# Recurrence layer: the running maximum is scanned as a distance from the next key, and GpSimd subtracts neighbouring input columns for the key products

## The diff under test

The scan now holds the distance of the maximum from the next key rather than the maximum: its input is the step from one key to the next, less the decay, and it takes the maximum with zero first and adds the step second. `top_carry` and `top_gap` are gone from VectorE. The steps come from TensorE, which multiplies the key weights with differences of neighbouring columns of `xn`; GpSimd makes those differences in two buffers, 7 for each chunk over the three tiles (2, 3 and 2), of 512 columns each. Backward units need the steps with the other sign: ScalarE turns each stored chunk round ahead of its second visit (`turn_round`). The number of matmuls and of ScalarE's exponentials is as before.

```diff
--- before.py
+++ after.py
@@ -1338,6 +1338,9 @@
     EDGE = (0, T)
     MOST_DECAY = 60.0
 
+    STEP_SOURCES = ((0, 1), (1, 0, 2), (2, 1))
+    STEP_HALVES = {0: slice(0, 64), 2: slice(64, 128)}
+
     def unit(u):
         t, s, d = u // (2 * STEPS), u // 2 % STEPS, u % 2
         return t, s, d, (s if d == 0 else STEPS - 1 - s)
...
-        kvg = sb("kvg", [P, TILES, TOKENS])
-        k, v, gate = (kvg[:, n, :] for n in range(3))
+        steps, v, gate = kvg[:, 0, :], kvg[:, 1, 0:TOKENS], kvg[:, 2, 0:TOKENS]
         h = sb("h", [P, SLOTS, T])
 
-        top = sb("top", [P, 2, T + 2])
-        gap = sb("gap", [P, 2, T])
+        gap = sb("gap", [P, 2, T + 1])
         own = sb("own", [P, 3, 2, T + 2])
         past = sb("past", [P, 2, 2, T])
...
         wo_raw = h[:, 2:4, :].rearrange("p s n -> p (s n)")[:, 0:7 * P].rearrange("p (b n) -> p b n", b=7)
-        col = sb("col", [P, 9, TILES])
-        LNG, LNB, WD, U, OB, DECAY, MINUS_DECAY, BONUS, PAST = range(9)
+        x_steps = sb("x_steps", [P, 2, T])
+        col = sb("col", [P, 11, TILES])
+        LNG, LNB, WD, U, OB, DECAY, MINUS_DECAY, BONUS, PAST, MINUS_TWICE, ZERO = range(11)
...
+
+        def steps_at(b):
+            return b * T + (1 if b >= STEPS // 2 else 0)
+
+        def steps_read(u):
+            t, s, d, c = unit(u)
+            return steps[:, steps_at(c) + d:steps_at(c) + d + T]
+
+        def in_chunk(b):
+            return slice(1 if b == 0 else 0, T)
+
+        def steps_before(i, t, b):
+            n = sum(len(STEP_SOURCES[s]) for s in range(t))
+            return (i * sum(len(s) for s in STEP_SOURCES) + n) * STEPS + len(STEP_SOURCES[t]) * ORDER.index(b)
...
+        stepped, step_taken = sem("stepped"), sem("step_taken")
...
 
         @block.gpsimd
         def _(pool):
+            def x_steps_of(i, t, b):
+                n = steps_before(i, t, b)
+                for a, s in enumerate(STEP_SOURCES[t]):
+                    m = n + a
+                    if m >= 2:
+                        before = step_ahead_of(i, t, b, a)
+                        if before[2]:
+                            pool.wait_ge(job_made, before[0] * TILES * JOBS + before[1] + 1)
+                        else:
+                            pool.wait_ge(step_taken, before[1])
+                    here, last = xn[:, s, b * T + in_chunk(b).start:b * T + T], xn[:, s, b * T + in_chunk(b).start - 1:b * T + T - 1]
+                    pool.tensor_tensor(x_steps[:, m % 2, in_chunk(b)], last, here, ALU.subtract).then_inc(stepped, 1)
+
             for i in range(pairs):
                 gn.power(pool, i)
+                for t in range(TILES):
+                    for n, b in enumerate(ORDER):
+                        if t == 0 and n <= 1:
+                            pool.wait_ge(normed, i * 2 + n + 1)
+                            pool.wait_ge(normed_rest, i * TILES + n + 1)
+                        elif t == 1 and n == 0:
+                            pool.wait_ge(normed_rest, (i + 1) * TILES)
+                        x_steps_of(i, t, b)
...
 
                 e = last_visit(t - 1, b)
-                if which == 0:
-                    act.wait_ge(trend, i * 3 * UNITS + max(3 * e + 3, 0))
+                if which == 1:
+                    act.wait_ge(sums, i * 4 * UNITS + max(4 * e + 2, 0))
+                    act.activation(v[:, b * T:(b + 1) * T], job_ps[:, m % BANKS, :], ACT.Copy).then_inc(job_read, 1)
+                    return
+
+                if b:
+                    e = max(e, backward_visit(t - 1, b - 1))
+                act.wait_ge(trend, i * UNITS + max(e + 1, 0))
+                sign, first = (-1.0 if d else 1.0), (1 if b == 0 else 0)
+                if b == STEPS // 2:
+                    act.activation(steps[:, steps_at(b) - 1:steps_at(b)], job_ps[:, m % BANKS, 0:1], ACT.Identity,
+                                   scale=sign, bias=col[:, MINUS_DECAY, t:t + 1])
+                act.activation(steps[:, steps_at(b) + first:steps_at(b) + T], job_ps[:, m % BANKS, first:T], ACT.Identity,
+                               scale=sign, bias=col[:, MINUS_DECAY, t:t + 1]).then_inc(job_read, 1)
+
+            def turn_round(i, u):
+
+                t, s, d, c = unit(u)
+                if d == 0:
+                    before = backward_visit(t, c - 1 if c > STEPS // 2 else c)
                 else:
-                    act.wait_ge(sums, i * 4 * UNITS + max(4 * e + 2, 0))
-                act.activation((k, v)[which][:, b * T:(b + 1) * T], job_ps[:, m % BANKS, :], ACT.Copy).then_inc(job_read, 1)
+                    before = forward_visit(t, c)
+                act.wait_ge(trend, i * UNITS + before + 1)
+                here = steps[:, steps_at(c) + (1 if c == 0 else 0):steps_at(c) + T]
+                act.activation(here, here, ACT.Identity, scale=-1.0, bias=col[:, MINUS_TWICE, t:t + 1]).then_inc(recast, 1)
 
             def exps(i, u):
-                t, d, body = unit(u)[0], unit(u)[2], BODY[unit(u)[2]]
-                here, mine = gap[:, u % 2, :], own[:, u % 3, 0, body]
+                d, body = unit(u)[2], BODY[unit(u)[2]]
+                ahead, here = gap[:, d, body], gap[:, d, SHIFTED[d]]
+                mine, theirs = own[:, u % 3, 0, body], own[:, u % 3, 1, body]
                 n = i * 4 * UNITS + 4 * u
                 if u >= 3:
                     act.wait_ge(frac_made, fractions_made(i, u - 3, second(u - 3)))
 
-                act.wait_ge(trend, i * 3 * UNITS + 3 * u + 3)
-                act.activation(mine, here, ACT.Relu, bias=col[:, MINUS_DECAY, t:t + 1]).then_inc(weighted, 1)
-                act.activation(here, here, ACT.Relu, bias=col[:, DECAY, t:t + 1], scale=-1.0).then_inc(weighted, 1)
+                act.wait_ge(trend, i * UNITS + u + 1)
+                act.activation(mine, ahead, ACT.Relu).then_inc(weighted, 1)
+                act.activation(theirs, ahead, ACT.Relu, scale=-1.0).then_inc(weighted, 1)
                 act.wait_ge(weighted, n + 1)
                 act.activation(mine, mine, ACT.Exp, scale=-1.0).then_inc(weighted, 1)
                 act.wait_ge(weighted, n + 2)
-                act.activation(here, here, ACT.Exp, scale=-1.0).then_inc(weighted, 1)
+                act.activation(here, theirs, ACT.Exp, scale=-1.0).then_inc(weighted, 1)
...
                         exps(i, v + 1)
                         if not second(v + 1):
                             copy(i, v + 1, 1)
-                        if v + 2 < UNITS and not second(v + 2):
-                            copy(i, v + 2, 0)
+                        if v + 2 < UNITS:
+                            if second(v + 2):
+                                turn_round(i, v + 2)
+                            else:
+                                copy(i, v + 2, 0)
...
+            def differences(i, m, t, b):
+
+                pe.wait_ge(job_read, i * TILES * JOBS + max(m - BANKS + 1, 0))
+                bank, at, n = job_ps[:, m % BANKS, :], in_chunk(b), steps_before(i, t, b)
+                for a, s in enumerate(STEP_SOURCES[t]):
+                    to = STEP_HALVES[s] if t == MIDDLE and s != MIDDLE else slice(0, P)
+                    last = s == STEP_SOURCES[t][-1]
+                    pe.wait_ge(stepped, n + a + 1)
+                    ins = pe.matmul(bank[to, at], wk[:, BLOCK[s, t], to], x_steps[:, (n + a) % 2, at],
+                                    start=(a == 0), stop=(t != MIDDLE and last) or to != slice(0, P))
+                    if not last:
+                        ins.then_inc(step_taken, 1)
+                ins.then_inc(job_made, 1)
...
-                product(i, kv_job(t, b, 0), wk, t, b)
+                differences(i, kv_job(t, b, 0), t, b)
                 product(i, kv_job(t, b, 1), wv, t, b)
...
-            def flip(d, a):
-                return a if d == 0 else a[:, ::-1]
-
-            def top_carry(i, u):
-                t, s, d, c = unit(u)
-                at, end = EDGE[d], EDGE[1 - d]
-                if s == 0:
-                    dve.memset(top[:, d, at:at + 1], NEG_INF).then_inc(trend, 1)
-                else:
-                    dve.tensor_copy(top[:, d, at:at + 1], top[:, d, end:end + 1]).then_inc(trend, 1)
 
             def top_scan(i, u):
                 t, s, d, c = unit(u)
-                at = EDGE[d]
-                dve.wait_ge(trend, i * 3 * UNITS + 3 * u + 1)
-                if not second(u):
+                last = EDGE[1 - d]
+                if u >= 2:
+                    dve.wait_ge(sums, i * 4 * UNITS + 4 * u - 4)
+                if second(u):
+                    dve.wait_ge(recast, i * BLOCKS + seconds(u) + 1)
+                else:
                     dve.wait_ge(job_read, i * TILES * JOBS + kv_job(t, c, 0) + 1)
-                dve.tensor_tensor_scan(flip(d, top[:, d, BODY[d]]), col[:, MINUS_DECAY, t:t + 1].to_broadcast([P, T]),
-                                       flip(d, k[:, c * T:(c + 1) * T]), top[:, d, at:at + 1], ALU.add, ALU.max).then_inc(trend, 1)
-
-            def top_gap(i, u):
```

(79 more changed lines are left out.)

## What the kernel has to compute

```python
def wkv_scan(w, u, k, v):                  # w: minus the decay, per channel
    def step(carry, kv_t):
        p, q, o = carry
        kt, vt = kv_t
        no = jnp.maximum(o, u + kt)
        A, Bw = jnp.exp(o - no), jnp.exp(u + kt - no)
        y = (A * p + Bw * vt) / (A * q + Bw)
        no2 = jnp.maximum(w + o, kt)       # the running maximum
        A2, B2 = jnp.exp(w + o - no2), jnp.exp(kt - no2)
        return ((A2 * p + B2 * vt, A2 * q + B2, no2), y)
...
k = jnp.einsum('btc,dc->btd', xs, Wk)
v = jnp.einsum('btc,dc->btd', xs, Wv)
r = jnp.einsum('btc,dc->btd', xs, Wr)
real_w = -jnp.exp(w_decay)
x_fwd = wkv_scan(real_w, u, k, v)
x_bwd = jnp.flip(wkv_scan(real_w, u, jnp.flip(k, 1), jnp.flip(v, 1)), 1)
h = jax.nn.sigmoid(r) * 0.5 * (x_fwd + x_bwd)
```

## The kernel as it stood

| What | Value |
|---|---|
| Time, median of 3 runs | 2440.85 us (2432.51 to 2559.37) |
| The profiled execution, its time | 2432.74 us |
| The profiled execution, its span | 2431.0 us |
| Spans of the eight cores | 2410.3 to 2431.0 us |
| Mean granted TensorE clock of the cores | 0.926 to 0.932 |
| Busy over the span: TensorE, VectorE | 1995.4 us (82%), 1801.5 us (74%) |
| Busy over the span: ScalarE, GpSimd | 1412.9 us (58%), 651.0 us (27%) |

### Its profile

One profiled execution on the slowest core, in us unless ns is written; L12 is line 12 of the kernel. 1 busy time (PEld: TensorE's weight loads), 2 busy tenths in 40 slices (PEclk: granted clock), 3 DMA queues, 4 the chain that ended last, 5 costly groups with the idle time before them and its releaser, 6 DMA issues. The chain is left out here.

```text
span 2431.0 us, 64950 instructions; the slowest of 8 cores (2410.3 to 2431.0 us)
## 1 busy us (share of the span) xinstructions
PE 1995.4 (82%) x26828; PEld 1396.3 (57%) x26828; DVE 1801.5 (74%) x3733; ACT 1412.9 (58%) x1977; POOL 651.0 (27%) x1558
## 2 busy tenths in 40 slices
PE   2899998999999999767675898978898978785767
PEld 2898998999999953656363332333322322274645
DVE  4777776777777466655765999999999998765565
ACT  3677777777777521255232777776767776435423
POOL 4777776777777423000000000000000000000000
PEclk9999999999999999788686999999999999987878
DMA  9898898889888617730513000112121306752142
GB/s 285 253 260 255 255 260 246 249 265 263 253 265 255 191 62 248 217 105 14 169 40 120 1 35 5 65 64 80 51 102 44 108 26 230 235 186 105 43 140 105
DMA packets 149125, 373.92 MB, mean 154 GB/s; under 512 B 14304, under 2 KB 27360, under 8 KB 144864
## 3 DMA queue, kind: packets, MB, share of 16 engines
q1 hardware_dynamic: 141920, 357.19, 47.6%
q10 hardware_dynamic: 6912, 12.59, 1.3%
HBM read 306.37 MB, written 63.36 MB: 152 GB/s over the span
## 5 line engine op out<-in xcount | busy, mean ns | idle before, releaser
L348 ACT ACTIVATE stat_y<-stat_conv_ps,stat_rstd 128x384 f32<-128x384 f32 x512 | 494.0, 970 | 213.1 <-PE stat_conv_ps L373 201.8
L373 PE MATMUL stat_conv_ps<-stat_patches,held 128*64 128x64 f32 x12288 | 497.4, 224 | 38.9 <-issue 35.6
L373 PEld LDWEIGHTS stat_conv_ps<-stat_patches,held 128*64 128x64 f32 x12288 | 475.2, 139 | 45.9 <-issue 42.3
L390 PE MATMUL stat_gram_ps<-stat_y 128*64 128x193 f32 x2048 | 419.5, 328 | 2.7 <-issue 2.4
L391 PE MATMUL stat_gram_ps<-stat_y 128*64 128x129 f32 x2048 | 370.7, 275 | 2.3 <-issue 2.1
L504 DVE BATCH_NORM_STATS2 stat_raw<-stat_patches 128x6 f32<-128x192 f32 x1024 | 290.1, 346 | 29.4 <-DMA stat_patches<-patches 28.9
L323 POOL TENSOR_TENSOR stat_rstd<-stat_var,stat_half 64x4 f32<-64x4 f32 x256 | 304.1, 1188 | 18.2
L530 DVE TENSOR_SCALAR stat_patches<-stat_patches,stat_group 128x384 f32<-128x384 f32 x768 | 304.9, 453 | 0.0
L392 PE MATMUL stat_gram_ps<-stat_y 128*64 128x65 f32 x2048 | 286.5, 221 | 1.9 <-issue 1.6
L392 PEld LDWEIGHTS stat_gram_ps<-stat_y 128*64 128x64 f32 x2048 | 252.8, 137 | 5.2 <-issue 4.9
L390 PEld LDWEIGHTS stat_gram_ps<-stat_y 128*64 128x64 f32 x2048 | 239.9, 138 | 2.7 <-issue 2.1
(11 more groups left out here) (351 smaller groups left out, 4129.5 us busy)
## 6 DMA issues: line engine op xcount, KB each, us to landing
stat_patches<-patches SPq DMA_DIRECT2D x512, 384.0 KB, 4.7
held<-after SPq DMA_DIRECT2D x20, 768.0 KB, 8.1
held<-after SPq DMA_DIRECT2D x5, 3072.0 KB, 13.6
f_again<-after SPq DMA_DIRECT2D x16, 768.0 KB, 5.8
after<-wkv_h ACTq DMA_DIRECT2D x48, 256.0 KB, 2.0
wkv_h_again<-after SPq DMA_DIRECT2D x14, 768.0 KB, 7.8
held<-L_toeplitz SPq DMA_DIRECT2D x1, 6144.0 KB, 24.3
held<-x SPq DMA_DIRECT2D x3, 2048.0 KB, 17.4
```

The source lines that it names most:

```text
L348: act.activation(to, of, ACT.Identity, scale=deviations(s, j)).then_inc(read_act, 1)
L373: ins = pe.matmul(conv_ps[64 * image:64 * image + 64, b % BANKS, PATCHES * c:PATCHES * (c + 1)], toeplitz[:, CHUNK * (s % CHUNKS) + GROUP ...
L390: pe.matmul(bank[0:64, 0:CH + 1], here[:, 0:B3], here, start=first, stop=final, skip_group_check=True)
```

## A guess before measuring

VectorE was taken to set the pace where the change acts, with TensorE close behind. 2441 us less 68 from removed VectorE work plus 106 from GpSimd's holds gave 2479 us, range 2430 to 2530.

## Timing with the edit

New time over old: 1.0155, so slower.

The changed kernel takes 2474.62 us (median of 4 runs, 2467.8 to 2504.97) against 2436.68 us for the kernel before on the same chip: a ratio of 1.0155, 95% interval 1.0122 to 1.0189. It is slower by about 38 us. The profiled execution has a span of 2474.7 us, and its cores have a mean TensorE clock of 0.925 to 0.930 against 0.926 to 0.932 before, so the mean clock is not the reason.

What follows compares the result with a forecast made beforehand.

Steps and rivals of the forecast that it cites:

- a gain of 68 us from VectorE: Recurrence: subtraction and carry copy leave VectorE in 96 units, at most 79 us, of which 68 were counted.
- a cost of 106 us from GpSimd: First visits: 112 GpSimd subtractions of 512 columns each hold VectorE for 0.95 us, 106 us in all.
- The main cause: First visits, where VectorE has no idle time: GpSimd's subtractions hold VectorE, costing 106 us against 68 gained.
- 1.57 us for 1024 columns: Trace before: a GpSimd operation made a VectorE instruction take 3.86 us where its neighbour took 2.29.
- The addition to 0.95 us: Per GpSimd subtraction: hold raised from 0.79 us, as both operands are full and each wait adds a restart.
- its slower case: Each subtraction holds VectorE 1.2 us (134 us) and TensorE waits for the middle tile's third difference: 2515 us.
- 68 of 79 us: Recurrence: 96 units times 0.83 us of removed VectorE work is at most 79 us; 68 were counted.
- 11% of room: Stretches where the change acts: TensorE has only some 11% of room before it binds, limiting the gain to 68 us.
- The idle time of ScalarE: Stretches where the change acts: ScalarE, busy 87.9 of 122 and 86.4 of 120 us, holds 48 more instructions.

## Review

### Why the prediction was right, and where its terms were not

The predicted 2479 us was met (2474.6), with the direction and the rough size of the loss, but partly by luck: two misses of about 40 us each cancelled. The forecast was a gain of 68 us from VectorE and a cost of 106 us from GpSimd. Measured as the length of the recurrence (from the first scan of the maximum to the last, median of eight cores), which was 697.8 us before and 737.5 after, the parts are a gain of 26 us and a cost of 66 us.

**The main cause held.** The kernel got slower because GpSimd's 112 subtractions cost more, 66 us, than the removal of two VectorE instructions in each unit brought, 26 us. With the subtractions left out of the changed kernel, the recurrence took 671.5 us instead of 737.5, and the kernel 0.9884 of the time before. Added to the kernel before, where nothing in the recurrence waits for them, they made the recurrence 72.2 us longer. The mechanism is that a VectorE instruction with two SBUF operands and a GpSimd instruction that reads SBUF don't run together: 94 of VectorE's 512-column instructions were held, 58 of them for 0.77 to 0.80 us. With memsets, which read nothing, in place of the subtractions, VectorE's scans were back at 1277 ns from 1379. The Trainium skill (SBUF — State Buffer, section "Who interferes with whom") says the same: such a pair contends for a shared read interface, while a GpSimd instruction that only writes does not, and the two runs agree with it.

**The size of one hold was over-estimated.** The trace before gave 1.57 us for 1024 columns, so 0.79 us for 512, and most holds measured 0.77 to 0.80: the reading was right. The addition to 0.95 us, for a second full operand and a restart, did not show. Divided by all 112 subtractions the growth of VectorE's durations, 72 us, is 0.64 us each, as the cases in which little or nothing was held are in it too. So the hold was 72 us where 106 were forecast.

**A second cost of GpSimd was left out of the sum.** TensorE has to wait for differences that sit in two buffers, and the middle tile needs three. The prediction had this only in its slower case. With memsets in place of the subtractions, which left VectorE's durations alone, the recurrence still took 691.2 us, 20 us more than without GpSimd's part. Counted in this order, 20 of the 66 us are the handshake and 46 the reading. The two overlap and do not simply add: when the reading came on top of the handshake, VectorE's busy time in the recurrence grew from 617.0 to 687.5 us, 70 us, while its idle time fell from 74.0 to 55.5 (slowest core of each). That the missing third buffer makes most of the 20 us was not tested.

**The gain was over-estimated.** It was to be 68 of 79 us, on the ground that TensorE had 11% of room. Two steps missed. The 79 us add up recorded durations, and these overlap: in the timeline of the kernel before, the instruction behind the subtraction starts 0.60 us behind the subtraction's start, though the subtraction is recorded with 0.68 us.

```profile
1592.49 0.68 DVE L1921 TENSOR_TENSOR wkv_gap<-wkv_top,wkv_kvg 128x512 f32<-128x512 f32 x1
1593.09 1.28 DVE L1947 TENSOR_TENSOR_SCAN wkv_past<-wkv_own,wkv_past,wkv_gap 128x512 f32<-128x512 f32 x1
```

From start to start the subtraction and the copy are worth about 0.60 and 0.06 us, and VectorE's busy time fell by 65.5 us once GpSimd was out of the way. Of these, the recurrence gained only 26. The larger miss is reading TensorE's room as an average over units. The first pair's first visits, where TensorE was busy for 134 of 156 us in the kernel before, gained 17 us (156 to 139); the second pair's first visits, where it was busy for 175 of 191 us, gained 6 (191 to 185). In its middle tile TensorE was busy for 65.7 of 68.4 us, and in the kernel before already for 64.7 of 67.6. With neither subtractions nor turning round, and then all but the first matmul of each key product left out, this stretch shrank by 6.3 us and the recurrence by 17, though VectorE's work was the same. The second visits, half of the units, gained only 5 us (172 to 169 and 181 to 179), and 19 when the turning round was left out as well (161 and 173); what takes the rest there stays open.

**The idle time of ScalarE did not hold its new work.** The 48 instructions that turn steps round were to be free, since ScalarE was busy 72% of the time. But they stand in its queue behind the weights of the unit ahead, and VectorE's scan waited 21.1 us for them. Taking them away shortened the recurrence by 10 us with the subtractions in place (737.5 to 727.5) and by 11 us without (671.5 to 660.2). With neither subtractions nor turning round, the kernel took 0.9828 of the time before, with wrong outputs: this is what the new form of the scan is worth if its steps cost no more than the keys did.

### What to carry to other kernels

Before moving work to GpSimd beside a VectorE that sets the pace, look in the trace for a place where the two already meet, and read the stretch of the VectorE instruction behind: here one such place gave the hold of one subtraction as 0.79 us, and most measured 0.77 to 0.80. Work taken off the leading engine is worth only what the next engine leaves of it in each stretch, so split the stage by kind of unit before summing. Count what an instruction is worth from its start to the start of the next, not by its recorded duration. And idle time on an engine does not make new work on it free, if another engine waits for that work: here 48 instructions on an engine with a quarter of its time idle cost 10 to 11 us.

### What the runs showed of the hardware

The hold is shorter than the instruction that causes it: an undisturbed subtraction of 512 columns took 1.03 us on GpSimd, and VectorE mostly lost 0.77 to 0.80 us by it. GpSimd pays too: its subtractions had a mean of 1.60 us in the changed kernel. The shortest and the spread stand in the source-line views of GpSimd (shortest, median, longest duration in ns), first the changed kernel, then the one with memsets:

```profile
L1606 POOL TENSOR_TENSOR wkv_x_steps<-held x112: 1032/1484/3171, 1317.6 to 1995.6; 128x512 f32<-128x512 f32 x98, 128x511 f32<-128x511 f32 x14
```

```profile
L1606 POOL MEMSET wkv_x_steps<- x112: 518/524/2393, 1330.8 to 1958.9; 128x512 f32 x98, 128x511 f32 x14
```

Of the 112 memsets 107 took 0.52 to 0.53 us, beside VectorE's scans and products of 512 columns too. The other five took 0.67 to 2.39 us, and all five ran beside VectorE's scaling instructions, which read one tensor: four of them beside the long ones that normalise `xn`. Here two memsets took 2.50 us instead of 1.04:

```profile
1658.50 2.41 DVE L2109 TENSOR_SCALAR held<-held,wkv_gn_rstd,wkv_gn_shift 128x4096 f32<-128x4096 f32 x1
1659.34 2.50 POOL L1606 MEMSET wkv_x_steps<- 128x512 f32 x2 [6.27 <-ACT held L1631]
```

So a GpSimd instruction that only writes gets past VectorE's instructions with two tensors, but these runs show it held beside a long one that scales a single tensor.
